# A 64-row slice in place of a zero-padded 128-row operand for the selection matmuls of a tree layer

## The chip, the cores and the metric

The program runs on one core of one Trainium2 chip. Its time is the device time of one launch, in microseconds. The kernel before took 1815.55 us (median of three runs, 1815.2 to 1816.28). One of its executions was profiled; every row below comes from that one.

## The reference

The model is a stack of four layers, each an attention and a feed-forward part, over x of 16 x 256 x 128 in float32. The change touches only the feed-forward part of the third layer, three "fast feedforward" trees that give q, k and v of a small attention. For each tree:

```python
cur = jnp.zeros((N,), jnp.int32)
for _ in range(DEPTH):                                  # DEPTH = 4: 15 nodes, 16 leaves
    score = jnp.einsum('nd,nd->n', xf, node_w[cur]) + node_b[cur]
    cur = 2 * cur + 1 + (score >= 0).astype(jnp.int32)
sel = jax.nn.one_hot(cur - N_NODES, N_LEAVES)
hidden_all = jax.nn.relu(jnp.einsum('nd,ldh->lnh', xf, w1) + b1[:, None, :])   # 16 leaves x 64
hidden = hidden_all * sel.T[:, :, None]
out = jnp.einsum('lnh,lho->no', hidden, w2) + sel @ b2
```

and then `x = x + softmax(q k^T / sqrt(128)) v` for each of the 16 batches.

## The kernel before, in words

The 4096 rows of x are 32 tiles of 128 rows, worked on in 8 groups of 4 tiles (512 rows, the moving width of most matmuls). A group g goes through 24 steps k, 8 for each of the three trees (p = k // 8): step k computes 128 of a tree's 1024 hidden units (two leaves) in `hidden`, and multiplies them by their part of w2 in `out`.

On TensorE `hidden` is four matmuls into one bank of pH (L1780 to L1783): w1 and x are each split into a high and a low part in the type float32r, which takes three matmuls, and the fourth (L1783) adds, for each row, b1 of the leaf that the row has chosen and minus 2^100 for the leaves that it has not, so that the relu of the evacuation clears them. Its stationary operand is a slice of `core.mix` in bf16, its moving operand `sel`, also bf16. `out` is three matmuls into pY (L1796: hh by w2h, hh by w2l, hl by w2h), and, after a tree's eighth step, a fourth with mix and sel that adds b2 (L1799).

`sel` has 64 meaningful partitions per tree: the 16 leaves in four copies, since mix holds the constants in three bf16 parts, and the mask. Both trees q and k fit in 128 partitions (q in 0 to 63, k in 64 to 127), and mix has two such planes: plane 0 for q and k, plane 1 for v. Before the change the matmul always reads all 128 partitions, and the half that belongs to the other tree is zero: in `sel` for q and k, one copy of `sel` for each tree p being made by VectorE with a mask column (0 or 1) as a multiplier (L1976), and for v also in mix, whose lower half is cleared by a memset (L1698).

No scheduler orders the work: the order on each engine is written out by hand, and a group's 24 steps are the same from the second group on. In step k TensorE issues hidden(k+1), then a piece of the attention of the group before (v_transposes L1805, scores L1813, turn L1822, attend L1831), then pieces of the routing of the next group (x_transposes L1753 in step 14, nodes L1759 in step 16, select L1769 in steps 20 and 21), then out(k). ScalarE makes hh from pH (L1879), VectorE makes hl from pH and hh (L1982), and out(k) waits for that hl. VectorE makes `sel` of the next group in steps 20 and 21. The first group has no attention beside it, and its routing runs ahead of it alone. After the last group only attention is left.

Two other places of the program matter to the prediction. The attention of the first layer, `mha(core, 0, ...)`, adds the key mask by a matmul with only 3 rows (L396, operands ones3 and nbias3) after each score matmul L392; the attention of the third layer, the same function, has no such matmul. And in the experts of the second layer a transpose of the last 64 rows of a tile uses 64 rows of the array (L1569).

Of the kernel before, what the change touches and what calls it, by code (L numbers as in the profile page):

```python
# [12 lines left out]
BF16 = mybir.dt.bfloat16  # L13
I32 = mybir.dt.int32
I8 = mybir.dt.int8
ALU = mybir.AluOpType
# [3 lines left out]
P = 128  # L20
# [3 lines left out]
H, HD = 16, 8  # L24
# [6 lines left out]
def need(eng, sem, value):  # L31

    if not isinstance(value, int) or value > 0:
        eng.wait_ge(sem, value)
# [27 lines left out]
class Core:  # L62
# [16 lines left out]
    def w(self, pack, name):  # L79
        lo, hi, rows = self.lay[pack][name]  # L80
        return self.pack[pack][0:rows, lo:hi]
# [1591 lines left out]
NT, LW, NLEAF = 3, 64, 16  # L1673
NCH = NLEAF * LW // P
STEPS = NT * NCH
SELP = 64
MIXC = NCH * P + P
BIG = 2.0 ** 100
GT_P = GT * P
# [9 lines left out]
def split_trees(core, st, dve):  # L1689

    w = lambda n: core.w("tree_full", n)
    dve.wait_ge(core.trees_loaded, 16)
    link = Chain(dve, st.sem("split"))
    t1, t2 = st.sb("t1", [P, MIXC], BF16), st.sb("t2", [P, MIXC], BF16)
    r = st.sb("r", [P, MIXC])
    dve.memset(core.mix[SELP:P, 1, :], 0.0)  # L1698
    for full, hi, lo in ((w("w1"), core.w1h, core.w1l), (w("w2"), core.w2h, core.w2l)):
        link(dve.tensor_copy(hi[:], full))  # L1700
        dve.tensor_tensor(lo[:], full, hi[:], ALU.subtract)
    part = lambda rows, i: core.w("tree", "part")[0:rows, i:i + 1]
    for n, (name, rows) in enumerate((("mixqk", P), ("mixv", SELP))):
        q = slice(0, rows)
        out = core.mix[q, n, :]
        link(dve.tensor_copy(t1[q, :], w(name)))
        link(dve.tensor_tensor(r[q, :], w(name), t1[q, :], ALU.subtract))
        link(dve.tensor_copy(t2[q, :], r[q, :]))
        link(dve.tensor_tensor(r[q, :], r[q, :], t2[q, :], ALU.subtract))
        link(dve.tensor_scalar(t1[q, :], t1[q, :], part(rows, 0), None, ALU.mult))  # L1710
        link(dve.scalar_tensor_tensor(t1[q, :], t2[q, :], part(rows, 1), t1[q, :], ALU.mult, ALU.add))
        link(dve.scalar_tensor_tensor(out, r[q, :], part(rows, 2), t1[q, :], ALU.mult, ALU.add))


def attention_trees(core):
# [5 lines left out]
    w = lambda n: core.w("tree", n)  # L1721
    SC = float(P) ** -0.5
    with Stage(core, "tree") as st:
        two = lambda name, shape, dt=F32: [st.sb(f"{name}{u}", shape, dt) for u in range(2)]
# [3 lines left out]
        r2, r3 = st.sb("r2", [P, GT * NT, 2, 2]), st.sb("r3", [P, GT * NT, 4, 2])  # L1728
        r4 = st.sb("r4", [P, GT * NT, 8, 2])
        oh = st.sb("oh", [P, GT, NT + 1, 4, NLEAF])  # L1730
        sel = two("sel", [P, NT, GT_P], BF16)
        hh, hl = two("hh", [P, GT_P], F32R), two("hl", [P, GT_P], F32R)
        qT, kT, vv = two("qT", [P, GT_P]), two("kT", [P, GT_P]), two("vv", [P, GT_P])
        vT = st.sb("vT", [P, GT_P])
# [3 lines left out]
        pX, pS, pT, pO = (st.ps(n, [P, 512]) for n in ("pX", "pS", "pT", "pO"))  # L1738
        pH = [st.ps(f"pH{u}", [P, 512]) for u in range(2)]
# [3 lines left out]
        rs_act, rs_dve = token_scales(core, st, MV[:, :, 1], RS[:], "a")  # L1743
        blk = st.block()
        past = lambda g: not isinstance(g, int) or g > 0

        @blk.tensor
        def _(pe):
            def x_transposes(g, u):
                need(pe, s["xh"], g + 1)  # L1750
                need(pe, s["sel"], NT * g)
                for j in range(GT):
                    ins = pe.transpose(pX[:, P * j:P * j + P], xh[:, j, :], ident)  # L1753
                ins.then_inc(s["xTp"], 1)
# [7 lines left out]
            def select(g, u, n):  # L1762
                if n == 0:
                    need(pe, s["oh"], g + 1)
                else:
                    need(pe, s["sel"], NT * g + 2)
                for j in range(GT):
                    src = oh[:, j, 2 * n:2 * n + 2, :, :].rearrange("p n r l -> p (n r l)")
                    ins = pe.transpose(pX[:, P * j:P * j + P], src, ident)  # L1769
                ins.then_inc(s["ohp"], 1)  # L1770

            def hidden(g, u, k):
                m = STEPS * g + k
                p, c = divmod(k, NCH)
                if k == 0:
                    need(pe, s["xs"], g + 1)
                    need(pe, s["sel"], NT * g + NT)
                need(pe, s["lo"], m - 1)
                k0 = slice(P * k, P * k + P)
                pe.matmul(pH[k % 2][:], core.w1h[:, k0], xTh[u][:], start=True, stop=False)  # L1780
                pe.matmul(pH[k % 2][:], core.w1h[:, k0], xTl[u][:], start=False, stop=False)  # L1781
                pe.matmul(pH[k % 2][:], core.w1l[:, k0], xTh[u][:], start=False, stop=False)  # L1782
                pe.matmul(pH[k % 2][:], core.mix[:, p // 2, P * c:P * c + P], sel[u][:, p, :], start=False, stop=True).then_inc(s["H"], 1)  # L1783

            def out(g, u, k):
                m = STEPS * g + k
                p, c = divmod(k, NCH)
                bank = pY[(u + p) % 2]
                if c == 0:
                    need(pe, s["y"], NT * g + p - 1)  # L1790
                need(pe, s["lo"], m + 1)
                k0 = slice(P * k, P * k + P)
                b2 = core.mix[:, p // 2, NCH * P:MIXC]
                parts = ((hh, core.w2h), (hh, core.w2l), (hl, core.w2h))
                for i, (h, w2) in enumerate(parts):
                    ins = pe.matmul(bank[:], w2[:, k0], h[k % 2][:], start=(c == 0 and i == 0), stop=False)  # L1796
                ins.then_inc(s["c"], 1)
                if c == NCH - 1:
                    pe.matmul(bank[:], b2, sel[u][:, p, :], start=False, stop=True).then_inc(s["Y"], 1)  # L1799

            def v_transposes(g, u):
                need(pe, s["y"], NT * (g + 1))
# [128 lines left out]
        def _(dve):  # L1931
# [9 lines left out]
            def route(g, u, step):  # L1941

                def link(n, ins):
                    ins.then_inc(s["own"], 1)
                    need(dve, s["own"], LINKS * g + n)
                if step == 0:
                    need(dve, s["xT"], g + 1)
                    link(1, dve.tensor_copy(xTh[u][:], xT[:]))
                if step == 1:
                    dve.tensor_tensor(xTl[u][:], xT[:], xTh[u][:], ALU.subtract).then_inc(s["xs"], 1)  # L1950
                if step == 2:
                    need(dve, s["np"], g + 1)
                    nb = w("node_b").rearrange("p (n l) -> p n l", l=NLEAF).unsqueeze(1).to_broadcast([P, GT, NT, NLEAF])
                    link(2, dve.tensor_tensor(zs[:].rearrange("p (t n) l -> p t n l", n=NT),
                                              pX[:, 0:GT * NT * NLEAF].rearrange("p (t n l) -> p t n l", n=NT, l=NLEAF), nb, ALU.add))
                    dve.tensor_scalar(go[:, :, :, 1], zs[:], 0.0, None, ALU.is_ge)
                    link(3, dve.tensor_scalar(go[:, :, :, 0], zs[:], 0.0, None, ALU.is_lt))
                if step == 3:
                    link(4, dve.tensor_tensor(r2[:], go[:, :, 1:3, :], go[:, :, 0, :].unsqueeze(3).to_broadcast([P, GT * NT, 2, 2]), ALU.mult))
                    r2f = r2[:].rearrange("p t a b -> p t (a b)")  # L1960
                    link(5, dve.tensor_tensor(r3[:], go[:, :, 3:7, :], r2f.unsqueeze(3).to_broadcast([P, GT * NT, 4, 2]), ALU.mult))
                    r3f = r3[:].rearrange("p t a b -> p t (a b)")
                    dve.tensor_tensor(r4[:], go[:, :, 7:15, :], r3f.unsqueeze(3).to_broadcast([P, GT * NT, 8, 2]), ALU.mult).then_inc(s["zero"], 1)
                if step == 4:
                    need(dve, s["zero"], g + 2)
                    need(dve, s["ohp"], 2 * g)
                    r4f = r4[:].rearrange("p t a b -> p t (a b)")
                    for j in range(GT):
                        leaves = r4f[:, NT * j:NT * j + NT, :].unsqueeze(2).to_broadcast([P, NT, 4, NLEAF])
                        ins = dve.tensor_copy(oh[:, j, 0:NT, :, :], leaves)  # L1970
                    ins.then_inc(s["oh"], 1)
                if step in (5, 6):
                    n = step - 5
                    need(dve, s["ohp"], 2 * g + n + 1)
                    for p in ((0, 1), (2,))[n]:
                        dve.tensor_scalar(sel[u][:, p, :], pX[:], w("part")[:, 3:4], w("part")[:, 4 + p % 2:5 + p % 2],  # L1976
                                          ALU.subtract, ALU.mult).then_inc(s["sel"], 1)

            def low(g, u, k):
                m = STEPS * g + k  # L1980
# [290 lines left out]
def packs(I):  # L2271
# [51 lines left out]
        first = np.concatenate([np.where(chosen, np.float32(BIG), np.float32(0)), np.zeros((NLEAF, P), np.float32)], 1)  # L2323
        mixes.append(np.concatenate([first] + 3 * [np.concatenate([own, b2], 1)]))
    copy = pidx % SELP // NLEAF
    part = np.stack([copy <= 1, copy == 2, copy == 3, copy == 0, pidx < SELP, pidx >= SELP], 1).astype(np.float32)
    out["tree_full"] = [
                   ("w1", np.concatenate([a.transpose(1, 0, 2).reshape(P, -1) for a in trees("w1")], 1)),
                   ("w2", np.concatenate([a.reshape(NCH, P, P).transpose(1, 0, 2).reshape(P, -1) for a in trees("w2")], 1)),
# [43 lines left out]
```

## Time and profile before

| what | value |
|---|---|
| time, median of 3 (lowest to highest) | 1815.55 us (1815.2 to 1816.28) |
| the profiled execution: its time, its span | 1815.55 us, 1813.7 us |
| TensorE (PE) busy, instructions | 1415.0 us (78%), 7716 |
| weight loads (PEld) busy | 1061.2 us (59%), 7749 |
| VectorE (DVE) busy | 1143.6 us (63%), 3741 |
| ScalarE (ACT) busy | 616.5 us (34%), 1055 |
| L1783, the selection matmul: weight loads, from to | 192, 1184.1 to 1562.7 us |
| L1799, the b2 matmul: weight loads, from to | 24, 1199.1 to 1565.3 us |

The page divides the span into 40 slices of 45 us and gives the busy share of each engine in tenths. The tree layer is slices 27 to 35 (about 1170 to 1580 us). A recorded matmul lasts from its start to a modelled end, which overlaps the start of the next; in a dense stretch the time of one is read from start to start. In a row the array shape stands ahead of the tile shape: 128*128 is a matmul on all 128 rows and columns, 64*128 one on 64 rows. The type float32r is shown as f32 for matmuls.

### The profile page before, as it was taken

The page shows a single profiled execution, that of the slowest core. Times are in us where ns is not written, and L with a number is a line of the kernel's source. Part 1 is how long each engine was busy: PE and PEld are TensorE (multiplying, and loading weights), DVE is VectorE, ACT ScalarE, POOL GpSimd, SP SyncE. Part 2 cuts the span into 40 slices and gives each one's busy share as a digit, 9 for nine tenths or more (in the row PEclk, how much of TensorE's full clock was granted, in tenths as well). Part 3 has the DMA queues.
Part 4 walks back from the last instruction along what each step waited for, and adds up shares of the span by engine and source line. Part 5 has one row for each costly group of instructions (what it writes and reads, how often), then busy time and mean ns, then how long its engine had stood idle before and what let it go on. Part 6 is the DMA issues. An engine that isn't in the chain of part 4 may idle for free. (4 is left out here: it accounts for less than half of the span.)

```text
span 1813.7 us, 26829 instructions
## 1 busy us (share of the span) xinstructions
PE 1415.0 (78%) x7716; PEld 1061.2 (59%) x7749; DVE 1143.6 (63%) x3741; ACT 616.5 (34%) x1055; POOL 265.5 (15%) x237
## 2 busy tenths in 40 slices
PE   3999976999976663302760999699999999789982
PEld 1666665998964453201540777567777777557761
DVE  5777774576647875670243888645556655578868
ACT  1444403444433220000110555334444444345541
POOL 1222100010101100064246222000000000032202
PEclk8999986999995555555875999799999999989995
DMA  6000000000000031002321000000000000000001
GB/s 218 1 0 0 0 1 1 1 2 0 1 1 1 0 124 30 0 20 84 113 69 32 1 0 0 1 1 1 1 1 0 0 0 1 1 1 0 0 1 47
DMA packets 38579, 34.21 MB, mean 19 GB/s; under 512 B 8672, under 2 KB 35552, under 8 KB 38112
## 3 DMA queue, kind: packets, MB, share of 16 engines
q1 hardware_dynamic: 35168, 26.78, 4.9%
q0 software_dynamic: 3328, 6.43, 1.1%
q8 instruction: 39, 0.64, 0.1%
q14 instruction: 44, 0.36, 0.1%
HBM read 24.15 MB, written 9.44 MB: 19 GB/s over the span
## 5 line engine op out<-in xcount | busy, mean ns | idle before, releaser
L392 PE MATMUL mha_pS<-mha_kbd,mha_qT 128*128 128x512 f32 x384 | 203.9, 616 | 3.6 <-ACT mha_qT L450 3.4
L484 POOL TENSOR_TENSOR mha_kbd<-KT,w_ctx 128x1024 f32<-128x1024 f32 x48 | 91.2, 1901 | 758.3 <-SPq L97 460.5
L1982 DVE SCALAR_TENSOR_TENSOR tree_hl<-tree_pH,tree_hh 128x512 fp32r<-128x512 f32 x192 | 132.4, 689 | 94.8 <-ACT tree_hh L1879 93.2
L425 PEld LDWEIGHTS mha_pO<-VB,mha_PT 128*128 128x128 f32 x1536 | 183.2, 192 | 10.8 <-issue 8.7
L425 PE MATMUL mha_pO<-VB,mha_PT 128*128 (+1 forms) x1536 | 178.3, 259 | 0.0
L1879 ACT ACTIVATE tree_hh<-tree_pH 128x512 fp32r<-128x512 f32 x192 | 114.6, 597 | 146.1 <-PE tree_pH L1783 112.1
L518 DVE TENSOR_REDUCE mha_nm<-mha_pS 128x8 f32<-128x512 f32 x192 | 131.6, 686 | 44.4 <-PE mha_pS L396 24.1
L521 DVE TENSOR_TENSOR mha_Z<-mha_pS,mha_nm 128x512 f32<-128x512 f32 x192 | 132.9, 692 | 19.3
L462 ACT ACTIVATE mha_PT<-mha_pT 128x1024 f32<-128x1024 f32 x96 | 98.3, 1024 | 136.5 <-PE mha_pT L407 136.0
L457 ACT ACTIVATE mha_PR<-mha_Z 128x1024 f32<-128x1024 f32 x96 | 101.5, 1057 | 86.1 <-DVE mha_Z L521 86.0
L407 PEld LDWEIGHTS mha_pT<-w_ctx,mha_PR 128*128 128x128 f32 x768 | 87.4, 141 | 38.4 <-issue 38.2
L1796 PE MATMUL tree_pY<-tree_hh,w2h 128*128 128x512 f32 x192 | 101.0, 526 | 5.5 <-DVE tree_hl L1982 5.2
L1124 ACT ACTIVATE ffn_hid<-ffn_pH,w_ffn 128x512 f32<-128x512 f32 x128 | 85.5, 687 | 54.3 <-PE ffn_pH L1049 53.7
L407 PE MATMUL mha_pT<-w_ctx,mha_PR 128*128 128x128 f32 x768 | 101.2, 275 | 0.0
L1233 DVE SCALAR_TENSOR_TENSOR ffn_acc<-ffn_pE,ffn_wt,ffn_acc 128x128 f32<-128x128 f32 x192 | 54.1, 344 | 71.1 <-PE ffn_pE L1062 71.0
L1062 PEld LDWEIGHTS ffn_pE<-W2R,ffn_hid 128*128 128x128 f32 x768 | 93.6, 192 | 4.4
L1062 PE MATMUL ffn_pE<-W2R,ffn_hid 128*128 128x128 f32 x768 | 93.8, 275 | 0.0
L1780 PE MATMUL tree_pH<-tree_xTh,w1h 128*128 128x512 f32 x192 | 80.8, 421 | 1.0 <-DVE tree_sel L1976 1.0
L1569 PE MATMUL exp_pX<-w_ctx,exp_xe 128*128 128x128 f32 (+1 forms) x48 | 12.2, 336 | 84.5 <-DMA exp_xe<-slots_in 84.5
L1782 PE MATMUL tree_pH<-tree_xTh,w1l 128*128 128x512 f32 x192 | 76.6, 399 | 0.0
L1796 PE MATMUL tree_pY<-tree_hl,w2h 128*128 128x512 f32 x192 | 76.2, 397 | 0.0
L1781 PE MATMUL tree_pH<-tree_xTl,w1h 128*128 128x512 f32 x192 | 76.1, 396 | 0.0
(422 smaller groups left out, 2822.8 us busy)
## 6 DMA issues: line engine op xcount, KB each, us to landing
w_tree_full<-in_tree_full_dram SPq DMA_DIRECT2D x1, 4224.0 KB, 14.2
exp_W<-in_L_W_dram SPq DMA_DIRECT2D x32, 128.0 KB, 2.3
slots_in<-route_zero SPq DMA_DIRECT2D x40, 64.0 KB, 1.8
w_rot<-in_rot_dram SPq DMA_DIRECT2D x1, 2307.0 KB, 8.7
X<-in_x_dram SPq DMA_DIRECT2D x8, 256.0 KB, 5.8
exp_xe<-slots_in SPq DMA_DIRECT2D x16, 128.0 KB, 3.0
slots_out<-exp_ye POOLq DMA_DIRECT2D x16, 128.0 KB, 2.9
out_dram<-X SPq DMA_DIRECT2D x8, 256.0 KB, 2.3
```

The costliest lines, as they stand in the source:

```text
L392: ins = pe.matmul(pS[:, n, :], qT[u][:, P * v:P * v + P], kbd[u][:, 8 * n:8 * n + 8, :], start=True, stop=not key_mask)
L407: ins = pe.transpose(pT[:, P * c:P * c + P], PR[v][:, P * c:P * c + P], ident)
L425: ins = pe.matmul(pOv[:, c, :], PT[v][:, P * c:P * c + P], VB[:, a.b(-2), c, :], start=True, stop=True)
L457: act.activation(PR[v][:], Z[v][:].rearrange("p h k -> p (h k)"), ACT.Exp, scale=HD ** -0.5).then_inc(s["P"], 1)
L462: act.activation(PT[v][:], pT[:], ACT.Copy).then_inc(s["PT"], 1)
L484: pool.tensor_tensor(kbd[u][:], kb, bmask.unsqueeze(2).to_broadcast([P, H, SK]), ALU.mult).then_inc(s["kbd"], 1)
L518: dve.tensor_reduce(mx, sc, AX.X, ALU.max, negate=True).then_inc(s["nm"], 1)
L521: dve.tensor_tensor(Z[v][:, HH * n:HH * n + HH, :], sc, mx.unsqueeze(2).to_broadcast([P, HH, SK]), ALU.add).then_inc(s["Z"], 1)
L1062: ins = pe.matmul(pE[p % 2][:, j, :], hc, core.W2R[:, P * r:P * r + P], start=(c == 0), stop=(c == 1))
L1796: ins = pe.matmul(bank[:], w2[:, k0], h[k % 2][:], start=(c == 0 and i == 0), stop=False)
L1879: act.activation(hh[k % 2][:], pH[k % 2][:], ACT.Relu).then_inc(s["h"], 1)
L1982: dve.scalar_tensor_tensor(hl[k % 2][:], pH[k % 2][:], 0.0, hh[k % 2][:], ALU.max, ALU.subtract).then_inc(s["lo"], 1)
```

## The change

The selection matmuls read only the 64 partitions of their own tree: partitions 0 to 63 of plane 0 for q, 64 to 127 of plane 0 for k, 0 to 63 of plane 1 for v, in mix and in sel alike. `sel` has two planes in place of three copies; one VectorE operation makes plane 0 for both trees, one of 64 partitions makes plane 1. The mask columns and the memset go, and the semaphore counts follow (two `sel` operations a group in place of three).

```diff
@@ split_trees
-    dve.memset(core.mix[SELP:P, 1, :], 0.0)
@@ attention_trees
-        sel = two("sel", [P, NT, GT_P], BF16)
+        sel = two("sel", [P, 2, GT_P], BF16)
+        rows = lambda p: (slice(SELP * (p % 2), SELP * (p % 2) + SELP), p // 2)
@@ TensorE
-                    need(pe, s["sel"], NT * g + 2)
+                    need(pe, s["sel"], 2 * g + 1)
...
-                    need(pe, s["sel"], NT * g + NT)
+                    need(pe, s["sel"], 2 * g + 2)
+                q, n = rows(p)
...
-                pe.matmul(pH[k % 2][:], core.mix[:, p // 2, P * c:P * c + P], sel[u][:, p, :], start=False, stop=True).then_inc(s["H"], 1)
+                pe.matmul(pH[k % 2][:], core.mix[q, n, P * c:P * c + P], sel[u][q, n, :], start=False, stop=True).then_inc(s["H"], 1)
...
-                b2 = core.mix[:, p // 2, NCH * P:MIXC]
+                b2 = core.mix[q, n, NCH * P:MIXC]
...
-                    pe.matmul(bank[:], b2, sel[u][:, p, :], start=False, stop=True).then_inc(s["Y"], 1)
+                    pe.matmul(bank[:], b2, sel[u][q, n, :], start=False, stop=True).then_inc(s["Y"], 1)
@@ VectorE, route
-                    for p in ((0, 1), (2,))[n]:
-                        dve.tensor_scalar(sel[u][:, p, :], pX[:], w("part")[:, 3:4], w("part")[:, 4 + p % 2:5 + p % 2],
-                                          ALU.subtract, ALU.mult).then_inc(s["sel"], 1)
+                    r = P if n == 0 else SELP
+                    dve.tensor_scalar(sel[u][0:r, n, :], pX[0:r, :], w("part")[0:r, 3:4], None, ALU.subtract).then_inc(s["sel"], 1)
@@ packs
-    part = np.stack([copy <= 1, copy == 2, copy == 3, copy == 0, pidx < SELP, pidx >= SELP], 1).astype(np.float32)
+    part = np.stack([copy <= 1, copy == 2, copy == 3, copy == 0], 1).astype(np.float32)
```

TensorE's instructions keep their number and order; lines from L1698 on move by a line or two. VectorE's row changes. Ahead of the first group, in the kernel before (tree_sel is sel, tree_hl is hl, tree_oh the one-hot choice that TensorE turns into pX):

```order
L1970 COPY tree_oh<-tree_r 128x192 x4
L1976 TENSOR_SCALAR tree_sel<-tree_pX,w_tree 128x512 x3
L1982 SCALAR_TENSOR_TENSOR tree_hl<-tree_pH,tree_hh 128x512 x13
L1936 TENSOR_SCALAR tree_xh<-X,MV,RS 128x128 x4
L1982 SCALAR_TENSOR_TENSOR tree_hl<-tree_pH,tree_hh 128x512 x3
```

and in the changed one:

```order
L1972 COPY tree_oh<-tree_r 128x192 x4
L1978 TENSOR_SCALAR tree_sel<-tree_pX,w_tree 128x512
L1978 TENSOR_SCALAR tree_sel<-tree_pX,w_tree 64x512
L1983 SCALAR_TENSOR_TENSOR tree_hl<-tree_pH,tree_hh 128x512 x13
L1938 TENSOR_SCALAR tree_xh<-X,MV,RS 128x128 x4
```

Three operations for `sel` became two, the second on 64 partitions. In steps 19 to 22 of a group, where the routing of the next group stands between the hl operations, VectorE had:

```order
L1970 COPY tree_oh<-tree_r 128x192 x4
L1982 SCALAR_TENSOR_TENSOR tree_hl<-tree_pH,tree_hh 128x512
L1976 TENSOR_SCALAR tree_sel<-tree_pX,w_tree 128x512 x2
L1982 SCALAR_TENSOR_TENSOR tree_hl<-tree_pH,tree_hh 128x512
L1976 TENSOR_SCALAR tree_sel<-tree_pX,w_tree 128x512
```

and now has:

```order
L1972 COPY tree_oh<-tree_r 128x192 x4
L1983 SCALAR_TENSOR_TENSOR tree_hl<-tree_pH,tree_hh 128x512
L1978 TENSOR_SCALAR tree_sel<-tree_pX,w_tree 128x512
L1983 SCALAR_TENSOR_TENSOR tree_hl<-tree_pH,tree_hh 128x512
L1978 TENSOR_SCALAR tree_sel<-tree_pX,w_tree 64x512
```

One operation fewer stands ahead of the hl of step 21. Nothing else moved.

## Rows read from the trace of the kernel before

**Rows 1.** The page, busy tenths of TensorE in 40 slices

```profile
PE   3999976999976663302760999699999999789982
```

**Rows 2.** Busy time by stretch: us, PE, PEld, DVE, ACT, POOL, clock, DMA, GB/s

```profile
1182.00:1566.00 384.00, 376.95 (x1727) 268.53 (x1760) 219.38 (x522) 158.88 (x315) 0.00 (x0) 0.99 0.00 1
```

**Rows 3.** Waits between 1182 and 1566 us: total us, times, longest us

```profile
PEld tree_pY L1796 <- DVE tree_hl L1982: 10.0, 21, 1.2
...
PE tree_pY L1796 <- DVE tree_hl L1982: 5.2, 9, 0.9
...
PEld tree_pX L1769 <- DVE tree_sel L1976: 2.1, 7, 0.3
```

**Rows 4.** Lines L1783 and L1799: weight loads, duration ns min/median/max

```profile
L1783 PEld LDWEIGHTS tree_pH<-tree_sel,mix x192: 95/95/146, 1184.1 to 1562.7; 128*128 128x128 bf16 x192
...
L1799 PEld LDWEIGHTS tree_pY<-tree_sel,mix x24: 95/96/99, 1199.1 to 1565.3; 128*128 128x128 bf16 x24
```

**Rows 5.** Timeline of TensorE, two tree steps: start us, us, engine, line

```profile
1294.84 0.39 PE L1783 MATMUL tree_pH<-tree_sel,mix 128*128 128x512 bf16 x1
1294.88 0.58 PE L1796 MATMUL tree_pY<-tree_hh,w2h 128*128 128x512 f32 x1
1295.30 0.39 PE L1796 MATMUL tree_pY<-tree_hh,w2l 128*128 128x512 f32 x1
...
1295.76 0.39 PE L1780 MATMUL tree_pH<-tree_xTh,w1h 128*128 128x512 f32 x1
...
1296.22 0.40 PE L1782 MATMUL tree_pH<-tree_xTh,w1l 128*128 128x512 f32 x1
1296.46 0.39 PE L1783 MATMUL tree_pH<-tree_sel,mix 128*128 128x512 bf16 x1
1296.69 0.61 PE L1831 MATMUL tree_pO<-tree_vv,tree_PT 128*128 128x128 f32 x4
```

**Rows 6.** Timeline of TensorE, first layer's attention, with the 3-row matmul

```profile
100.39 1.02 PE L392 MATMUL mha_pS<-mha_kbd,mha_qT 128*128 128x512 f32 x2
101.35 0.39 PE L396 MATMUL mha_pS<-nbias,ones 3*128 x1
101.66 1.09 PE L407 MATMUL mha_pT<-w_ctx,mha_PR 128*128 128x128 f32 x8
102.59 1.02 PE L392 MATMUL mha_pS<-mha_kbd,mha_qT 128*128 128x512 f32 x2
```

**Rows 7.** Timeline of TensorE, third layer's attention, without it

```profile
1060.70 1.02 PE L392 MATMUL mha_pS<-mha_kbd,mha_qT 128*128 128x512 f32 x2
1061.56 1.04 PE L407 MATMUL mha_pT<-w_ctx,mha_PR 128*128 128x128 f32 x8
1062.43 0.38 PE L381 MATMUL mha_pQ<-w_ctx,mha_xh 128*128 128x128 f32 x2
```

**Rows 8.** Timeline of TensorE in the experts, around a 64-row matmul

```profile
901.51 0.27 PE L1569 MATMUL exp_pX<-w_ctx,exp_xe 128*128 128x128 f32 x1
...
901.71 0.14 PEld L1569 LDWEIGHTS exp_pX<-w_ctx,exp_xe 64*128 64x128 f32 x1 [0.17 <-issue]
...
901.92 0.81 PE L1576 MATMUL exp_pH<-exp_xT,exp_W 128*128 128x320 f32 x2
...
902.29 0.43 PE L1576 MATMUL exp_pH<-exp_xT,exp_W 128*128 128x320 f32 x1
...
902.56 0.43 PE L1576 MATMUL exp_pH<-exp_xT,exp_W 128*128 128x320 f32 x1
```

**Rows 9.** Timeline ahead of the first tree group, and around the memset

```profile
1178.95 1.53 DVE L1976 TENSOR_SCALAR tree_sel<-tree_pX,w_tree 128x512 bf16<-128x512 f32 x2 [1.21 <-PE tree_pX L1769]
...
1180.53 1.12 PE L1769 MATMUL tree_pX<-w_ctx,tree_oh 128*128 128x128 f32 x4 [1.62 <-DVE tree_sel L1976]
1181.68 0.81 DVE L1976 TENSOR_SCALAR tree_sel<-tree_pX,w_tree 128x512 bf16<-128x512 f32 x1 [1.21 <-PE tree_pX L1769]
...
782.65 0.54 DVE L1698 MEMSET mix<- 64x576 uint32 x1 [0.18 <-issue]
...
847.57 0.49 DVE L1619 COPY exp_xT<-exp_pX 128x320 f32<-128x320 f32 x1 [38.66 <-PE exp_pX L1569]
```

**Rows 10.** Busy time by stretch, first layer's attention, columns as in Rows 2

```profile
55.00:220.00 165.00, 165.00 (x968) 109.96 (x967) 121.46 (x297) 76.19 (x111) 33.01 (x26) 1.00 0.00 0
```

More of the change, by code:

```diff
@@ L1750, in x_transposes @@
                 need(pe, s["xh"], g + 1)
-                need(pe, s["sel"], NT * g)
+                need(pe, s["sel"], 2 * g)
                 for j in range(GT):
@@ L1787, in out @@
                 p, c = divmod(k, NCH)
+                q, n = rows(p)
                 bank = pY[(u + p) % 2]
```

## The prediction, made before the changed kernel was run

> **What bounds the kernel now.** I read the page first, for where the edited lines lie, and then only views of that stretch. The slices [rows 1] show TensorE at 9 tenths through the tree layer; VectorE and ScalarE are lower. The busy time of the stretch from the first to the last selection matmul [rows 2] is 376.95 us of 384 on TensorE, 219.38 on VectorE, 158.88 on ScalarE: TensorE is the bound, at a clock of 0.99, which is 2.4 GHz but for the first microseconds. The waits [rows 3] say how little slack it has: by the weight loads, it waited 10.0 us in 21 places for hl and 2.1 us in 7 for sel, 12.1 us in all. So what is added to TensorE's row here is paid almost in full, and what is taken from VectorE is worth at most a share of 12.1 us. How dense the row is shows in the timeline [rows 5]: from L1783 at 1294.84 to the next at 1296.46 is 1.62 us for seven matmuls, 0.23 each. L1782 to L1783 is 0.24, L1783 to the attend matmul behind it 0.23, and L1783 to the second L1796 0.46, two matmuls' worth.
>
> **What the change does to TensorE.** The same matmuls run in the same order, 512 columns each. But 192 + 24 = 216 of them [rows 4] turn from 128*128 into 64*128, each alone between full-height ones. The trace of before has such lone short ones in two places.
>
> The first is the 3-row mask matmul of the first attention, beside the same code without it. With it, L392 to L396 is 0.96 us and without it L392 to L407 is 0.86 [rows 6, 7]: 0.10 to get in. L396 lasts 0.31 to the next start [rows 6], where a 512-column bf16 matmul among full ones takes 0.23 [rows 5]: 0.08 to get out, and with the rounding of four starts up to 0.09; I take 0.09, the price of the way in on 64 rows (below). The eight transposes behind it take 0.93 us to the next start against 0.87 [rows 6, 7]: 0.06 more, since the first one's weights were not loaded ahead.
>
> The second is the transpose on 64 rows, the shape that the change makes. From the full transpose before it to its own start is 0.20 us [rows 8], against (1.04 - 0.27) / 7 = 0.11 for transposes in a row [rows 7]: 0.09 to get in. Its weights start at 901.71, with the matmul and not before it. The next, full-height L1576 starts 0.21 later, though 64 columns are fewer than the 128 that take 0.11; and L1576's first takes 0.37 to its second, while the second takes 0.27 to the third [rows 8]: 0.10 for ordinary float32 weights that could not be loaded early. So 64 rows behave like 3 rows.
>
> There is a gap at each change of shape, in and out, and then an uncovered weight load.
>
> The Trainium skill, in TensorEngine Tiling (Array Packing), Key Properties, has a rule for this: changing the tiling mode, not just the tile, drains TensorE. Its page TensorE: Matmul & The Clock Gate, Single matmul latency, puts the fixed part of a lone matmul at about 166 ns at the full clock, so that with two whole drains for each short matmul the gaps alone would be an estimate of 216 x 0.33 = 72 us. By the rows the pair of gaps is 0.18, and the sum goes by the rows.
>
> Sum for TensorE. Getting in: 0.10 less the 0.01 that L1782 to L1783 already has over its neighbours, 0.09. Getting out: 0.09. 216 x 0.18 = 38.9 us. The weight load behind: what follows L1783 is a transpose (turn in 4 steps of 24, v_transposes, x_transposes, and select twice: 8 of 24) in 7 of the 8 groups, 56 in all, at 0.06 = 3.4 us; behind the other 160 (out, attend, nodes, and L1780 after L1799) float32 or float32r weights, at 0.10 = 16.0 us. The trace has no float32r weights behind a short matmul; I take the float32 ones. The bounds are 0.06 (the transposes' price) and 0.19 (a whole recorded load is longer than what the rows show uncovered, and 0.09 more on 160 would be 14 us). Together 58.3 us.
>
> **What hides some of it.** A wait for hl or sel shrinks when TensorE comes later. It can take no more than what was added since the data it waits for left TensorE, and that is one or two short matmuls, about 0.25 each. The 21 waits for hl average 0.48 [rows 3], so about 21 x 0.27 = 5.7 us of the 10.0 goes; all 2.1 us for sel goes too, by that and by the missing VectorE operation: 7.8. Steps with a wait too short to be listed add something; I take 10 us, between 7.8 and 12.1 (all listed waits); the far bounds are 0, and 17 with an allowance of 0.03 in each of the 168 steps of seven groups.
>
> In the first group's routing the second select waited for two sel operations, 1.53 us from 1178.95; it now waits for one of 0.81: 0.7 us off the path [rows 9]. In steady groups the third operation is in the absorbed waits above. The 64-partition operation I count at the same 0.81. The memset of 0.54 us is worth nothing: VectorE then finishes its splitting and sits idle for 38.66 us until the experts' first result [rows 9].
>
> Net: 58.3 - 10 - 0.7 = 47.6 us. On the profiled execution's own time, 1815.55 us (span 1813.7 and 1.85 around it), which is also the median of the runs, that makes 1863 us. The stages before and after are joined to this one in a row, so nothing behind it can take the time back.
>
> **The rivals.**
>
> A, only the gaps count. The weight load behind is covered after all, because hl is the last thing in many steps, and all waits give way: 38.9 - 17 - 0.7 = 21 us, 1837 us. For it: half of the hand-overs from L1783 go straight to L1796, whose load already starts late. Against it: in rows 5 that late load costs nothing (0.46 for two), so there is cover now, and a gap takes it away.
>
> B, TensorE gets sparse enough that the granted clock falls for parts of the stage. At the lower level (1.2 GHz) a step's seven matmuls would take about 3.0 us in place of 1.6; if a tenth of the 384 us went so, 38 us would come on top: 1901 us. Against it: the first attention, with two changes of shape every 2.2 us and the same kind of gap, held 1.00 for 165 us [rows 10].
>
> C, the other side: faster. A change of shape is free for bf16 matmuls whose other half of the array stands idle, and what is left is VectorE's saving: 0.7 us ahead, 2.1 us of waits for sel, and in seven groups up to 0.2 us of the wait of out(21), whose hl stood behind two sel operations: 4.2 us, 1811.3 us. It decides if getting in and out cost under 0.02 us for a matmul (216 x 0.02 = 4.3). The trace's float32 64-row transpose and its bf16 3-row matmul speak against it at 0.18. The Trainium skill has a rule on this side: TensorE: Matmul & The Clock Gate, Part 3, The mechanism, says that a weight load overlaps a running matmul when its row group differs. By that the load of a 64-row matmul might even come early; the 64-row load in rows 8 did not.
>
> D, the change is made in the program but the array is still run at full height for it: then only 0.7 + 2.1 = 2.8 us go, 1812.7 us. Rows 8 name the shape 64*128 for exactly such operands, so it is unlikely.
>
> **How the numbers follow.** The main case 0.72, with its own range 1852 to 1877 (58.3 - 0.7 - 17 - 4.3, the last for two hundredths of each of the 216; and 58.3 - 0.7 + 3.2, no wait absorbed and 160 loads worse by 0.02). A 0.12, B 0.07, C 0.04, D 0.03, other 0.02. A measurement of this kernel can tell 0.2%, 3.6 us, from no change. Slower: main, A, B and half of the other, 0.92; C gives 0.04 faster; D and the rest 0.04 the same. The range leaves out B, C and D and takes in most of the way to A: 1842 to 1880.
>
> **What would show each step.** In the changed profile the lines L1780 to L1783 are L1781 to L1784, and L1796 is L1798; L1784 is listed as 64*128. In a step with nothing between, L1784 to the second L1798 takes about 0.65 where it was 0.46, and L1783 to L1784 about 0.33 where it was 0.24; the step from 1.62 to about 1.90. The gap ahead of turn's transposes goes from 0.23 to 0.31. The busy shares of VectorE and ScalarE in the stage fall, the stage's clock stays 1.00, and the waits of L1798's load for hl fall to about half. Everything before 1178 us and after the last group stands as before. I am wrong if L1784 starts 0.24 behind L1783 and its followers have their weights loaded during it (C, D), if the sum of waits for hl grows, or if the stage's clock falls (B).

## The result, and the profile after

The changed kernel took 1866.84 us (median of 4, 1865.54 to 1868.61) where the kernel before took 1815.38 (median of 4, 1811.81 to 1816.28): a ratio of 1.0297, 95% interval 1.0276 to 1.0318. It is 51.5 us slower; the forecast was 1863 us, 47.6 slower.

Where it went shows in the counterparts of [rows 4]. In the changed kernel, the view of lines L1784 and L1801 (L1783 and L1799 before), duration in ns min/median/max, then first and last start:

```profile
L1784 PEld LDWEIGHTS tree_pH<-tree_sel,mix x192: 92/93/100, 1184.1 to 1614.3; 64*128 64x128 bf16 x192
...
L1801 PEld LDWEIGHTS tree_pY<-tree_sel,mix x24: 92/93/93, 1202.9 to 1617.0; 64*128 64x128 bf16 x24
```

All 216 are 64*128. The first starts at 1184.1 us in both kernels, the last at 1614.3 against 1562.7: the stage from the first to the last selection matmul is 430.2 us against 378.6, +51.6. This pair of starts measures the stage in all runs below, since it leaves out what the rest of the program does; that rest varies by several us between executions of the same code (the first L1784 starts at 1175.5 us in one of the runs below, at 1184.1 here).

The timeline of TensorE over one step with nothing between, in the changed kernel (start us, us, engine, line):

```profile
1343.30 0.39 PE L1784 MATMUL tree_pH<-tree_sel,mix 64*128 64x512 bf16 x1
1343.62 0.51 PE L1798 MATMUL tree_pY<-tree_hh,w2h 128*128 128x512 f32 x1
1343.96 0.40 PE L1798 MATMUL tree_pY<-tree_hh,w2l 128*128 128x512 f32 x1
...
1344.89 0.40 PE L1783 MATMUL tree_pH<-tree_xTh,w1l 128*128 128x512 f32 x1
1345.22 0.39 PE L1784 MATMUL tree_pH<-tree_sel,mix 64*128 64x512 bf16 x1
```

Against [rows 5]: the matmul before the short one lasts 0.33 us to the next start where it lasted 0.24; the short one 0.32 where a full one lasted 0.23; and from L1784 to the second L1798 it is 0.66 where it was 0.46, since the first L1798's weights start only now. The step from L1784 to L1784 is 1.92 us, 1.62 before. Behind L1784 a transpose starts 0.31 later (1376.97 to 1377.28, shown with run 7 below).

The stretch and the waits of the changed kernel, in the columns of [rows 2] and [rows 3]:

```profile
1182.00:1618.00 436.00, 431.95 (x1760) 266.60 (x1760) 213.60 (x515) 160.02 (x315) 0.00 (x0) 0.99 0.00 1
```

```profile
PEld tree_pY L1798 <- DVE tree_hl L1983: 8.7, 24, 1.0
...
PE tree_pY L1798 <- DVE tree_hl L1983: 2.8, 8, 0.6
...
PEld tree_pX L1769 <- DVE tree_sel L1978: 1.2, 1, 1.2
```

The clock did not fall once it was up (0.99, and 0.99 before). TensorE is busy for 431.95 of 436 us, about the same share as before: a gap of 0.09 us lies under the modelled end of the matmul before it, so the busy time does not show it, and only the starts do. The 7 waits for sel in steady groups are gone; the one left is ahead of the first group.

The waits for hl seem to have fallen only from 10.0 to 8.7 us by the weight loads. But 14 of those 24 are no waits. Each is 0.23 us, like this one in the step at 1343.30 above (first VectorE's hl, then two loads of L1798, a step apart):

```profile
1342.67 0.67 DVE L1983 SCALAR_TENSOR_TENSOR tree_hl<-tree_pH,tree_hh 128x512 fp32r<-128x512 f32 x1
...
1343.62 0.19 PEld L1798 LDWEIGHTS tree_pY<-tree_hh,w2h 128*128 128x128 f32 x1 [0.23 <-DVE tree_hl L1983]
...
1345.54 0.19 PEld L1798 LDWEIGHTS tree_pY<-tree_hh,w2h 128*128 128x128 f32 x1 [0.23 <-issue]
```

The hl was done at 1343.34, 0.28 us ahead of the load, and the load a step later stands idle just as long and is put down to nothing. In all 14 places the second L1798 starts 0.66 us behind L1784, as where nothing waits. It is the gap that holds up the load. The other 10 are 5.6 us, of 10.0 before; by the matmuls the waits fell from 5.2 to 2.8.

One part of the 51.6 us is not TensorE's added work. Behind the routing of the first group (TensorE is busy for 1.1 of the 4 us from 1176 in both kernels) its granted clock is at 0.50 (1.2 GHz), and it rises to 1.00 at 1187.6 us in the kernel before and only at 1191.0 in the changed one. The same stretch, in the columns of [rows 2], before and then changed:

```profile
1187.60:1191.00 3.40, 3.40 (x16) 2.38 (x15) 0.92 (x3) 1.20 (x2) 0.00 (x0) 1.00 0.00 0
...
1187.60:1191.00 3.40, 3.40 (x8) 1.93 (x8) 0.70 (x2) 0.60 (x1) 0.00 (x0) 0.50 0.00 0
```

The first three steps from L1784 to L1784 took 8.0 us here. In run 6 below, with the same 64 rows there and the clock up 2.0 us into the stage, they took 5.9. In the kernel before they took 5.9, and 5.2 in run 2 with the clock up 1.5 us into the stage. So the later rise is worth about 2.1 less 0.7, an estimate of 1.4 us of the 51.6. Where the stages below differ by little, their first three steps are given too.

### The profile page after: what moved, and what is told of

Same layout as the page of the kernel before. It is cut to its first block and busy times, and to the rows that moved or that the text cites. A ratio compares the mean times of both kernels' runs of the same rounds, so it can differ in the third digit from the quotient of the medians.

```text
span 1867.0 us, 26853 instructions
## 1 busy us (share of the span) xinstructions
PE 1470.1 (79%) x7749; PEld 1059.4 (57%) x7749; DVE 1136.3 (61%) x3732; ACT 617.3 (33%) x1055; POOL 267.5 (14%) x237
## 5 line engine op out<-in xcount | busy, mean ns | idle before, releaser
L1798 PE MATMUL tree_pY<-tree_hh,w2h 128*128 128x512 f32 x192 | 97.9, 510 | 2.9 <-DVE tree_hl L1983 2.8
L1781 PE MATMUL tree_pH<-tree_xTh,w1h 128*128 128x512 f32 x192 | 79.4, 413 | 0.9 <-DVE tree_sel L1978 0.9
L1569 PE MATMUL exp_pX<-w_ctx,exp_xe 128*128 128x128 f32 (+1 forms) x48 | 12.3, 339 | 83.4 <-DMA exp_xe<-slots_in 83.4
L1783 PE MATMUL tree_pH<-tree_xTh,w1l 128*128 128x512 f32 x192 | 76.6, 399 | 0.0
L1798 PE MATMUL tree_pY<-tree_hh,w2l 128*128 128x512 f32 x192 | 76.1, 396 | 0.0
L1798 PE MATMUL tree_pY<-tree_hl,w2h 128*128 128x512 f32 x192 | 76.1, 396 | 0.0
```

## The experiments

"Stage" is the time from the first start of the selection matmul's weights to the last, 378.6 us in the kernel before and 430.2 in the changed one. Each ratio is to the kernel before, with its 95% interval.

**1. TensorE's part alone** (all 216 matmuls on 64 rows, VectorE as before).

```diff
-                pe.matmul(pH[k % 2][:], core.mix[:, p // 2, P * c:P * c + P], sel[u][:, p, :], ...)
+                q = slice(SELP * (p % 2), SELP * (p % 2) + SELP)
+                pe.matmul(pH[k % 2][:], core.mix[q, p // 2, P * c:P * c + P], sel[u][q, p, :], ...)
...
-                b2 = core.mix[:, p // 2, NCH * P:MIXC]
+                b2 = core.mix[q, p // 2, NCH * P:MIXC]
```

> The kernel before with TensorE's part of the change alone: all 216 selection matmuls read 64 rows, while VectorE still makes three copies of sel. Theory (a gap at each change between full-height and 64-row matmuls, and an uncovered weight load behind): 216 x 0.18 + 56 x 0.06 + 160 x 0.10 = 58 us less 5 to 10 of waits, so 1863 to 1870 us, 0 to 3 us above the changed kernel; step time without attention 1.91 us. Rival (the loss comes from the two trees sharing one plane of sel, or from the changed VectorE work): within 5 us of the kernel before.

Measured 1870.82 us, ratio 1.0296 (1.0271 to 1.0322), stage 429.7 us (1183.9 to 1613.6). The loss is TensorE's part. The list of waits still has 1.6 us for sel in 7 places, 0.23 each, but those are again the gap. Two weight loads of L1769, a step apart:

```profile
1337.41 0.42 PEld L1769 LDWEIGHTS tree_pX<-w_ctx,tree_oh 128*128 128x128 f32 x4 [0.23 <-issue]
...
1339.72 0.42 PEld L1769 LDWEIGHTS tree_pX<-w_ctx,tree_oh 128*128 128x128 f32 x4 [0.23 <-DVE tree_sel L1978]
```

They start 0.31 and 0.32 us behind their L1784, though only the second could wait for sel. So TensorE's delay alone is enough to remove those waits. What the missing VectorE operation adds shows in the step of the second select: 2.49 us here and 2.31 in the changed kernel (2.50 before, 2.06 in run 2), 1.3 us in seven groups. The changed kernel's stage is not shorter for it only because the clock rose 6.9 us into that one and 2.4 into this one (first three steps 8.0 against 6.1 us).

**2. VectorE's part alone** (two sel operations, matmuls on all 128 rows).

```diff
-    core.mix = sb("mix", [P, 2, MIXC], BF16)
+    core.mix = sb("mix", [P, NT, MIXC], BF16)      # one plane for each tree, the other half zero
...
-                pe.matmul(..., core.mix[q, n, P * c:P * c + P], sel[u][q, n, :], ...)
+                pe.matmul(..., core.mix[:, p, P * c:P * c + P], sel[u][:, p // 2, :], ...)
```

(against the changed kernel; the third plane takes two more memsets, and the constants of mix are also split in two column halves, for memory.)

> VectorE's part alone: two sel operations a group as in the changed kernel, but TensorE reads 128 rows throughout; mix has three planes with the other tree's rows zero, and is split in two column halves for want of memory, ahead of the experts where VectorE idles. Theory: slightly faster than before, 0.8 us from the first group's routing and 1 to 2.5 us of waits for sel and hl in seven groups: 1812 to 1814 us, step 22 of a group 2.3 in place of 2.5 us. Rival (the sharing costs something, or the gain is absorbed elsewhere): 1815 or above.

Measured 1809.92 us (9 runs), ratio 0.9961 (0.9944 to 0.9979): 7.7 us less, more than expected. The stage is 374.1 us, 4.5 less, of which 0.7 is the earlier rise of the clock; the routing ahead of it gives 0.8 more. The other part has nothing to do with trees: GpSimd's scatters in the second layer took 39.6 us in place of 43.7, which run 9 takes up.

**3 and 6. 96 rows against 64 rows**, for the q and v trees' L1783 alone, 128 of 192, everything else as before.

```diff
+                q = slice(0, (96, P, 96)[p])       # run 3;  (SELP, P, SELP)[p] in run 6
-                pe.matmul(pH[k % 2][:], core.mix[:, p // 2, P * c:P * c + P], sel[u][:, p, :], ...)
+                pe.matmul(pH[k % 2][:], core.mix[q, p // 2, P * c:P * c + P], sel[u][q, p, :], ...)
```

> The kernel before with L1783 on 96 rows (0 to 95) for the q and v trees, 128 of its 192, b2 and the k tree at 128 rows. Theory (what costs is the array being divided; 96 rows don't fit in a half and leave it whole): within 1 us of before, step time 1.62. Rival (any matmul with fewer than 128 rows among full ones costs it): 128 x 0.28 = 36 us less 4 of waits, about 1847 us.

> The counterpart of the 96-row run: the kernel before with L1783 on 64 rows for the q and v trees, 128 of its 192, b2 and the k tree at 128 rows. Theory (cost in proportion to the number of lone 64-row matmuls): 128 x 0.28 = 36 us less 4 to 6 of waits, about 1847 us. Rival (the 96-row run shows that fewer rows alone cost nothing, so the loss is from rows 64 to 127 or from b2): near 1817.

The line's weight loads, 96 rows:

```profile
L1784 PEld LDWEIGHTS tree_pH<-tree_sel,mix x192: 95/97/146, 1183.5 to 1562.2; 96*128 96x128 bf16 x128, 128*128 128x128 bf16 x64
```

and 64 rows:

```profile
L1784 PEld LDWEIGHTS tree_pH<-tree_sel,mix x192: 92/93/100, 1175.5 to 1583.3; 64*128 64x128 bf16 x128, 128*128 128x128 bf16 x64
```

The two differ by 32 rows of the operands. The stage with 96 rows is 378.7 us, as before (378.6), and the kernel took 1819.94 us, ratio 1.0014 (0.9998 to 1.0031). With 64 rows the stage is 407.8, +29.2, and the kernel took 1849.29 us, ratio 1.0195 (1.0166 to 1.0224); its four runs spread from 1835.94 to 1856.5, and the profiled one is the fastest. Reading fewer than 128 rows costs nothing by itself: 96 are free, and 64, which fit into half of the array, cost. No run tried a number between them. The 29.2 us for 128 short matmuls is 0.23 each, and the 51.6 for 216 in the changed kernel 0.24: the loss goes with their number.

**4. The selection matmul first in hidden**, against the changed kernel.

```diff
+                pe.matmul(pH[k % 2][:], core.mix[q, n, ...], sel[u][q, n, :], start=True, stop=False)
-                pe.matmul(pH[k % 2][:], core.w1h[:, k0], xTh[u][:], start=True, stop=False)
+                pe.matmul(pH[k % 2][:], core.w1h[:, k0], xTh[u][:], start=False, stop=False)
...
-                pe.matmul(pH[k % 2][:], core.mix[q, n, ...], sel[u][q, n, :], start=False, stop=True)...
```

> The changed kernel with the selection matmul as first of the four in hidden, not last. In 23 places it then stands right behind the b2 matmul, on the other 64 rows in 16 of them and on the same in 7. Theory (the gap is one of changing the division of the array, not of changing the half, and not one for each short matmul): 23 x 0.29 = 6.7 us saved, but the load behind it is always a float32r one, 56 x 0.05 = 2.8 us more: 4 us below the changed kernel, about 1863. The start of L1784's successor behind L1801 then shows 0.21 to 0.24 us and no gap. Rival (each short matmul, or each change of half, has its gaps): 3 us above the changed kernel.

Measured 1859.72 us, ratio 1.0232 (1.021 to 1.0254). The stage, by the last of the four matmuls of hidden (1179.5 to 1600.3), is 420.8 us: 9.4 less than the changed kernel, where 4 was expected. Two stretches of its timeline of TensorE show why. The b2 matmul (L1801) and the selection matmul of the next tree (L1781 in this kernel) on different halves of the rows:

```profile
1248.48 0.40 PE L1798 MATMUL tree_pY<-tree_hl,w2h 128*128 128x512 f32 x1
1248.81 0.39 PE L1801 MATMUL tree_pY<-tree_sel,mix 64*128 64x512 bf16 x1
1248.81 0.39 PE L1781 MATMUL tree_pH<-tree_sel,mix 64*128 64x512 bf16 x1
1249.13 0.50 PE L1782 MATMUL tree_pH<-tree_xTh,w1h 128*128 128x512 f32 x1
...
1283.93 0.40 PE L1798 MATMUL tree_pY<-tree_hl,w2h 128*128 128x512 f32 x1
1284.26 0.39 PE L1801 MATMUL tree_pY<-tree_sel,mix 64*128 64x512 bf16 x1
1284.49 0.38 PE L1781 MATMUL tree_pH<-tree_sel,mix 64*128 64x512 bf16 x1
1284.80 0.50 PE L1782 MATMUL tree_pH<-tree_xTh,w1h 128*128 128x512 f32 x1
```

At 1284.26 both use rows 0 to 63 (v, then q of the next group): the second starts 0.23 later, at the full rate and with no gap. At 1248.81 one uses rows 0 to 63 and the other 64 to 127: they start in the same hundredth of a microsecond, and the next full-height matmul comes 0.32 later, as after one. Two matmuls for the time of one, in 16 of the 23 places, at 0.23 each is 3.7 us; with the 4 expected that makes 7.7 of the 9.4. Another 0.9 is the clock, which rose earlier in this stage (first three steps 7.1 us against 8.0). The gap is one of changing the division of the array; changing the half costs nothing. The Trainium skill, TensorEngine Tiling (Array Packing), Key Properties, has both: a drain at a change of mode, and tiles that can load and multiply in parallel. This trace agrees with both, for operands that go to different PSUM banks as these do.

**5. Each L1784 as two matmuls of 256 columns**, against the changed kernel.

```diff
-                pe.matmul(pH[k % 2][:], core.mix[q, n, P * c:P * c + P], sel[u][q, n, :], ...)
+                for a in range(2):
+                    x = slice(a * GT_P // 2, (a + 1) * GT_P // 2)
+                    ins = pe.matmul(pH[k % 2][:, x], core.mix[q, n, P * c:P * c + P], sel[u][q, n, x], ...)
```

> The changed kernel with each L1784 split into two matmuls of 256 columns, same 64 rows, same weights, one behind the other. Theory (a gap at each change between full and half height, whatever stands between two changes): about the same 512 columns, at most 0.05 us more for the second load, so 0 to 10 us above the changed kernel, and no gap between the two (0.11 to 0.16 us from start to start). Rival (a gap and an uncovered load at each short matmul): 192 x 0.28 = 54 us above it, about 1920.

Measured 1865.96 us, ratio 1.0276 (1.0253 to 1.0299), stage 429.4 us (1182.1 to 1611.5). A stretch of its timeline of TensorE:

```profile
1300.82 0.40 PE L1783 MATMUL tree_pH<-tree_xTh,w1l 128*128 128x512 f32 x1
1301.14 0.39 PE L1786 MATMUL tree_pH<-tree_sel,mix 64*128 64x256 bf16 x2
1301.46 0.50 PE L1801 MATMUL tree_pY<-tree_hh,w2h 128*128 128x512 f32 x1
```

Both together still take 0.32 us to the next full-height one. The stage has 192 more short matmuls and is 0.8 us shorter, and the first three steps alone, where the clock rose earlier, are 0.9 shorter: the extra matmuls cost nothing. The price is for a change of shape, not for a short matmul.

**7. Normalising in step 13 in place of 12**, against the changed kernel.

```diff
-                        if k == 12:
+                        if k == 13:
                             normalise(g + 1, 1 - u)
```

> The changed kernel with VectorE's normalising of the next group in step 13 in place of 12. The wait in step 14 (hl behind the residual of the attention and the four normalising operations) took 0.7 us in most groups and was where the predicted absorption of waits fell short. Theory: it goes, 3 to 5 us below the changed kernel, step 14 at 2.15 in place of 2.7 us. Rival (the wait moves one step on, to the transposes or the hl of step 14): no gain.

Measured 1863.12 us, ratio 1.0263 (1.0241 to 1.0285), an interval that overlaps the changed kernel's; the stage decides: 426.9 us (1179.6 to 1606.5) against 430.2, 3.3 less. The same place, step 13 of a group, in the two timelines of TensorE. The changed kernel:

```profile
1376.97 0.39 PE L1784 MATMUL tree_pH<-tree_sel,mix 64*128 64x512 bf16 x1
1377.28 0.44 PE L1824 MATMUL tree_pT<-w_ctx,tree_pr 128*128 128x128 f32 x2
1378.32 0.51 PE L1798 MATMUL tree_pY<-tree_hh,w2h 128*128 128x512 f32 x1 [0.60 <-DVE tree_hl L1983]
```

and with the normalising a step later:

```profile
1371.71 0.39 PE L1784 MATMUL tree_pH<-tree_sel,mix 64*128 64x512 bf16 x1
1372.03 0.44 PE L1824 MATMUL tree_pT<-w_ctx,tree_pr 128*128 128x128 f32 x2
1372.22 0.48 PE L1798 MATMUL tree_pY<-tree_hh,w2h 128*128 128x512 f32 x1
```

The wait of 0.60 us is gone, and nothing waits in its place. The waits for hl by the weight loads are 5.4 us now, of which 3.2 are the 14 gaps. So most of what was left of them was one wait a group, whose source lies just ahead of it: VectorE does the residual of the attention and four normalising operations before that hl.

**8. The fastest by tree changes alone**: full-height matmuls, two sel operations (run 2) and the normalising of run 7.

> Full-height matmuls, two sel operations, and normalising in step 13. Theory: 4 to 6 us below the full-height run since its row has no added gaps that cover part of the wait, about 1805 us; a version faster than both kernels.

Measured 1805.88 us (6 runs), ratio 0.9936 (0.9916 to 0.9956), stage 370.2 us (1182.1 to 1552.3), 3.9 less than run 2 (4.4 apart from their first three steps, in which the clock rose later here) and 8.4 less than before.

**9. The kernel before with mix's constants split in column halves.**

```diff
-    for n, (name, rows) in enumerate((("mixqk", P), ("mixv", SELP))):
-        out = core.mix[q, n, :]
+    for n, name, rows, m in (... for a in range(2)):          # m: one of two halves of the 1152 columns
+        out = core.mix[q, n, m]
```

> The kernel before with nothing changed but the splitting of mix's constants by VectorE in two column halves (28 operations half as wide in place of 14, about 2 us more VectorE time). The full-height run gained 4 us more than its tree stage explains, and its GpSimd scatters took 39.6 us in place of 43.7. Theory (narrower VectorE operations get in the way of GpSimd's scatters less): scatters at 39 to 41 us and 3 to 4 us off the time, about 1811; the tree stage stays. Rival (something else in the full-height kernel, or chance): scatters at 43 to 44 us, time as before.

Measured 1814.07 us (12 runs), ratio 0.9972 (0.9959 to 0.9985). Lines of GpSimd between 780 and 846 us in the kernel before (busy us, mean ns, idle before):

```profile
L1504 POOL DMA_INDIRECT slots_in<-XH,slots x32 | 43.7, 1365 | 147.1 <-DVE slots L1489 137.7 <-issue 9.4
```

and in this one, to 850 us:

```profile
L1504 POOL DMA_INDIRECT slots_in<-XH,slots x32 | 39.0, 1220 | 147.1 <-DVE slots L1489 137.6 <-issue 9.4
```

4.7 us less for the same 32 scatters, and 4.1 us off the median, by the width of VectorE's operations alone. From the first scatter to the experts' first transpose (L1569) it is 58.9 us where it was 63.1, so the scatters are on the path.

**10. All of it, with w1 and w2 split in six pieces too.**

```diff
-        link(dve.tensor_copy(hi[:], full))
-        dve.tensor_tensor(lo[:], full, hi[:], ALU.subtract)
+        for a in range(6):
+            m = slice(GT_P * a, GT_P * a + GT_P)
+            link(dve.tensor_copy(hi[:, m], full[:, m]))
+            dve.tensor_tensor(lo[:, m], full[:, m], hi[:, m], ALU.subtract)
```

> Full-height matmuls, two sel operations, normalising in step 13, and the splitting of w1 and w2 in six pieces of 512 columns as well. If width is what delays the scatters: 2 to 5 us less than the version with half-split constants, about 1801 us. Rival (VectorE's total time beside them counts, not the width): no gain or a loss of 1 us.

Measured 1799.15 us (5 runs), ratio 0.989 (0.9868 to 0.9912), the fastest of all, and a larger gain over run 8 than the 2 to 5 us expected. GpSimd's line in it:

```profile
L1504 POOL DMA_INDIRECT slots_in<-XH,slots x32 | 32.4, 1012 | 147.0 <-DVE slots L1489 137.6 <-issue 9.4
```

Its scatters take 11.3 us less than before, 1012 ns each. In the kernel before two of them take 3.81 us, beside VectorE's operations on 3072 columns (GpSimd's timeline):

```profile
786.33 3.81 POOL L1504 DMA_INDIRECT slots_in<-XH,slots  x1 [0.30 <-issue]
790.45 3.81 POOL L1504 DMA_INDIRECT slots_in<-XH,slots  x1 [0.31 <-issue]
```

## Why the prediction was right, and where not

**The bound.** Right. TensorE bounded the stage, and what was added to it came out almost in full: 51.6 us.

**The price of the edges.** Right. 0.09 in and 0.09 out, read off a 3-row and a 64-row matmul elsewhere in the program [rows 6 to 8], came back as 0.33 against 0.24 and 0.32 against 0.23. Runs 1, 3, 5 and 6 show that it is this: it goes with the number of changes between full and half height, not with the sharing of sel, fewer rows as such (96) or the number of short matmuls.

**The weight load behind.** Right: 0.66 against 0.46 for L1784 to the second L1798 is 0.20, 0.09 for the gap and 0.11 for the load, where 0.10 was taken. Rival A, which had this load hidden, is out.

**The sum.** Right: 58.3 us was forecast for the additions. The starts of the changed trace, in nanoseconds, give 90 in, 91 out, about 105 for the load behind and 56 behind transposes, and 214 of the 216 short matmuls lie between the two ends of the stage: 214 x 0.181 + 158 x 0.105 + 56 x 0.056 = 58.5.

**What hides some of it.** Right in kind, too large in size. The prediction took 10 us of absorbed waits, between 7.8 and 12.1. The stage leaves 58.5 less 51.6, 7 us; but 1.4 of the 51.6 is the clock, so about 8.4 us were hidden, inside its bounds and 1.6 under the figure taken. Of the terms, 21 x 0.27 was too large: it takes 0.27 us off each wait for hl, as if all were as long as their mean. The wait in step 14, one a group, did shrink by that much, by the one short matmul between the departure of its data and its own place: 5.5 us in seven groups before, 3.6 after. But eleven of the 21 last only 0.17 to 0.19 us, and could give 2.0 us in place of 3.0. The rest of the 1.6 lies in the allowance for waits too short to be listed, which no run separates. The sign given for this step, waits for hl at about half, came true, though the list of waits hides it: 5.6 of 10.0 us without the 14 gaps. Run 7 shows what holds up step 14: 3.3 us disappear by moving VectorE's normalising. The 2.1 us for sel went as forecast.

**The routing ahead of the first group.** Right in size. The changed kernel's rows that answer to [rows 9]:

```profile
1179.69 0.75 DVE L1978 TENSOR_SCALAR tree_sel<-tree_pX,w_tree 128x512 bf16<-128x512 f32 x1 [1.21 <-PE tree_pX L1769]
...
1180.50 1.11 PE L1769 MATMUL tree_pX<-w_ctx,tree_oh 128*128 128x128 f32 x4 [0.84 <-DVE tree_sel L1978]
```

From the first sel operation to the second select it is 0.81 us where it was 1.58. It does not show in the start of the stage, since everything ahead of it was 0.7 us later in that execution.

**The memset.** This step failed, for a small sum. The prediction put the memset of 0.54 us at nothing, since VectorE idles afterwards. It looked at VectorE alone: GpSimd's scatters run beside that work and are on the path. The changed kernel's line:

```profile
L1504 POOL DMA_INDIRECT slots_in<-XH,slots x32 | 42.9, 1340 | 147.0 <-DVE slots L1489 137.6 <-issue 9.4
```

That is 0.8 us less than the 43.7 before, all of it in the first scatter, which takes 2.58 us in the kernel before and in runs 1, 3 and 6, which have the memset, and 1.77 or 1.76 in the changed kernel and runs 4, 5 and 7, which do not.

**The total.** The forecast of 47.6 us was 3.9 short. 1.4 is the clock, which the sum left out, and 1.6 the absorbed waits; the memset works the other way by 0.8. The 1.7 that remain are within what executions of the same code differ by. That the total came so near is in part luck: the clock and the memset are not in the sum, and pull opposite ways.

**The other rivals.** B is out: the clock of the stretch is 0.99 in both. C (a change of shape is free) and D (the array is run at full height anyway) are out by the form 64*128 and the gaps. Part of C was true in another way than it said: two half-height matmuls on different halves do run at once (run 4), but here they nearly always stand alone. VectorE's saving, which C priced at 4.2 us, was real: 4.5 in the stage, 0.7 of it the clock, and 0.8 ahead of it (run 2). The changed kernel paid over ten times that on TensorE, and its delay left only 1.3 of the stage's part to gain.

## What to carry to other kernels

Zero rows in a matmul's operand are free; a lone matmul that fits into half of the array is not, and costs 0.18 us for the two changes of shape and up to 0.11 for the weight load behind it that can no longer be hidden. Either keep the full height (96 of 128 rows were free of it here) and save on the engine that builds the operand, or gather half-height matmuls so that many stand between two changes, on both halves at once where their banks differ. And before counting on waits to absorb what is added, look at what lies between the data's departure and the wait, and take each wait at its own length and not at the mean. An idle time ahead of a weight load is a wait only if the step is longer for it.

## What the runs showed of the hardware that I had not expected

Two bf16 matmuls of 512 columns on rows 0 to 63 and 64 to 127, with different banks as output, start in the same hundredth of a microsecond and together last as long as one (run 4); two on the same half follow at 0.23 us.

GpSimd's indirect DMAs slow down beside wide VectorE operations: 3.81 us for one beside 3072-column operations, 0.97 to 1.32 where VectorE works on 512 or 576 columns or rests (run 10). Cutting VectorE's operations from 3072 and 1152 columns to 512 and 576, more instructions for the same work, took the 32 scatters from 43.7 to 32.4 us and gave, with the tree changes, the fastest kernel. The Trainium skill, SBUF — State Buffer, Who interferes with whom, has the rule: VectorE and GpSimd share a pair of SBUF ports, and a VectorE instruction that takes it holds it to its end. These runs agree. Neither the cast nor the subtraction can be cleared. VectorE's timeline of the kernel before, beside the scatter of 786.33 to 790.14 shown with run 10:

```profile
785.00 3.36 DVE L1701 TENSOR_TENSOR w1l<-w_tree_full,w1h 128x3072 fp32r<-128x3072 f32 x1
788.27 1.75 DVE L1700 CAST w2h<-w_tree_full 128x3072 fp32r<-128x3072 f32 x1
```

A scatter that nothing holds up takes 0.97 us, so this one would have been done a microsecond ahead of the cast if the subtraction did not delay it; and it ends 0.12 us behind the end of the cast. No run widened one of the two alone.
